# Expert mixture with tokens on the partitions in the down products, and the products issued ahead of the routing

## The reference, cut to the stage that is changed

The kernel computes four layers, each an attention part and a gating part. The change touches the gating part of layer 3 alone, a mixture of eight experts with the best two weighted per token. In the kernel's words, tokens are 2048 = BATCH x SEQ, the hidden size is 128, each expert has 512 inner units.

## Time and profile before

| what | before |
|---|---|
| median of 3 runs | 2995.31 us (2989.35 to 2996.79) |
| profiled execution | 2988.75 us, span 2987.0 us |
| TensorE busy, whole span | 2362.2 us (79%) |
| VectorE busy, whole span | 1835.7 us (61%) |
| ScalarE busy, whole span | 1490.1 us (50%) |
| stage of the mixture, 2704 to 2969 us: TensorE busy | the whole stretch |
| granted TensorE clock, 2674 to 2704 us | 0.50 |
| granted TensorE clock, 2770 to 2969 us | 1.00 |

### The profile page before, as it was taken

How to read it: one execution, slowest core, us unless ns; L and a number is a source line. 1 busy time by engine, 2 the same in 40 slices (tenths; PEclk the granted TensorE clock), 3 DMA queues, 4 the chain that set the end, 5 groups by cost and what they waited for, 6 DMA issues and landing times. The chain is left out here.

```text
span 2987.0 us, 46980 instructions
## 1 busy us (share of the span) xinstructions
PE 2362.2 (79%) x18323; PEld 968.0 (32%) x18426; DVE 1835.7 (61%) x3278; ACT 1490.1 (50%) x3040; POOL 228.2 (8%) x336
## 2 busy tenths in 40 slices
PE   5797888887876599886433556999999999858998
PEld 2463454435352233241222321222222222223333
DVE  4443766566664677526998248888888886323333
ACT  3354555445454367743000042777777777843333
POOL 2001211030301022200000020000000000000000
PEclk8999999989998699987555676999999999978999
DMA  3311000000001411000000011000000000010000
GB/s 115 69 34 57 1 1 1 1 29 1 1 1 43 135 23 23 12 29 1 3 3 3 2 65 49 12 1 12 12 12 12 1 12 1 1 57 0 0 1 14
DMA packets 33738, 63.46 MB, mean 21 GB/s; under 512 B 8172, under 2 KB 11669, under 8 KB 32365
## 3 DMA queue, kind: packets, MB, share of 16 engines
q1 hardware_dynamic: 33516, 60.45, 7.3%
HBM read 39.98 MB, written 19.92 MB: 20 GB/s over the span
## 5 line engine op out<-in xcount | busy, mean ns | idle before, releaser
L1170 ACT ACTIVATE arena<-psum 128x512 f32<-128x512 f32 (+1 forms) x1472 | 770.5, 593 | 302.2 <-PE psum L699 198.8
L1478 DVE TENSOR_REDUCE m_part<-psum 128x2 f32<-128x1024 f32 (+1 forms) x640 | 744.2, 1205 | 132.4 <-PE psum L666 114.2
L699 PE MATMUL psum<-arena 128*128 128x512 bf16 (+3 forms) x1593 | 454.2, 352 | 30.7 <-ACT arena L1170 11.5
L728 PE MATMUL psum<-arena 128*32 128x512 f32 (+3 forms) x3392 | 385.6, 538 | 19.3 <-ACT arena L1170 8.5
L666 PE MATMUL psum<-arena 24*128 24x512 bf16 (+4 forms) x1664 | 295.3, 370 | 64.6 <-DVE m_part L1478 28.6
L699 PEld LDWEIGHTS psum<-arena 128*128 128x128 bf16 x1696 | 131.4, 97 | 441.8 <-ACT arena L1170 292.6
L948 PE MATMUL psum<-arena 64*32 64x32 bf16 x6144 | 63.1, 190 | 180.9 <-issue 96.2
L1864 DVE TENSOR_TENSOR arena<-psum,arena 128x512 f32<-128x512 f32 x128 | 88.5, 692 | 184.2 <-ACT arena L1382 184.2
L1382 ACT ACTIVATE arena<-psum,arena 128x512 f32<-128x512 f32 x128 | 87.8, 687 | 170.3 <-PE psum L1030 170.3
L666 PEld LDWEIGHTS psum<-arena 24*128 24x128 bf16 (+1 forms) x1664 | 72.4, 92 | 284.2 <-issue 155.6
L1903 POOL TENSOR_TENSOR arena<-arena 128x512 f32<-128x512 f32 x64 | 112.3, 1754 | 649.9 <-DVE arena L1589 649.9
(11 more groups left out here) (250 smaller groups left out, 3346.0 us busy)
## 6 DMA issues: line engine op xcount, KB each, us to landing
parts<-arena SPq DMA_DIRECT2D x72, 256.0 KB, 3.3
arena<-parts SPq DMA_DIRECT2D x64, 192.0 KB, 5.6
arena<-parts SPq DMA_DIRECT2D x64, 96.0 KB
arena<-in_f_w SPq DMA_DIRECT2D x2, 2048.0 KB
arena<-arena SPq DMA_DIRECT2D x128, 4.0 KB
arena<-in_f_tab SPq DMA_DIRECT2D x1, 2048.0 KB
arena<-in_f_qk SPq DMA_DIRECT2D x2, 1024.0 KB
arena<-in_f_up SPq DMA_DIRECT2D x1, 2048.0 KB
```

Of the source, the lines that this page charges most:

```text
L699: mm = pe.matmul(dst[:, at:at + q1 - q0], keys_of(r, True, slot, c, slice(kt * P, (kt + 1) * P)), B.Q[a.key_rows(r, True), slot, c, base + ...
L728: mm = pe.matmul(dst[r, q0:q1], B.V[:, b, g, kt, r], p, start=first and k == 0, stop=last and k == len(segs) - 1, skip_group_check=True)
L1170: act.activation(B.PT[:, n % 8, 0:cols], bank[a.logit_banks[n % len(a.logit_banks)]][:, 0:cols], ACT.Exp, scale=a.scale) \
L1478: dve.tensor_reduce(row[:, h0:h1 + 1:h1 - h0], score_ring[r % 2].rearrange("p (r x) -> p r x", r=2)[:, :, 0:x1 - x0], AX_X, ALU.max).then_ ...
```

```diff
--- before.py
+++ after.py
@@ -357,9 +357,9 @@
         c.weights("f2", "f2_w")
         signs = c.f32(P)
         c = Carver()
-        c.weights("f3", "f3_wr", "f3_w1", "f3_b1", "f3_w2", "f3_b2", "f3_selw")
-        g3 = c.f32(4 * BL).rearrange("p (s t) -> p s t", s=4)
-        gw3 = c.f32(4 * BL).rearrange("p (s t) -> p s t", s=4)
+        c.weights("f3", "f3_wr", "f3_w1", "f3_b1", "f3_w2", "f3_b2")
+        g3 = c.f32(8 * BL).rearrange("p (s t) -> p s t", s=8)
+        mix3 = c.f32(TOK).rearrange("p (t d) -> p t d", t=TILES)
         wT3 = c.f32(TOK)
         r3 = [c.f32(TILES * E3).rearrange("p (t e) -> p t e", t=TILES) for _ in range(9)]
         v3 = [c.f32(TILES) for _ in range(5)]
@@ -438,7 +438,7 @@
         PREP["a3"], ATT["a3"], POST["a3"] = prep_events(rotated=False), tiled_events(A3), post_events(A3)
         LAM = Events("lam_", weight=1, prod=1, sum=1, exp=1, part=1, neg=1)
         MO = Events("pick_", logit=1, max=1, sub=1, exp=1, sum=1, inv=1, prob=1, top=16, idx=16, idxf=1, den=1, rden=1,
-                    o0=1, o1=1, m0=1, m1=1, w=1, wn=1, turn=4, wT=4, wb=32, h=128, gelu=128, gw=128, out=4, z=4)
+                    o0=1, o1=1, m0=1, m1=1, w=1, wn=1, turn=4, wT=4, h=128, gelu=128, gw=128, mix=128, out=4, z=4)
         POOLED = event("pool_step", 3)
         POOLED.n = 0
         counted_events = len(sems)
@@ -1009,43 +1009,55 @@
             for t in range(TILES):
                 mm = pe.matmul(bank[0][:, t * E3:(t + 1) * E3], xnT[:, t * P:(t + 1) * P], R["f3_wr"], start=True, stop=True)
             mm.then_inc(MO["logit"].sem, 1)
-            pe.wait_ge(*MO["wn"](1))
-            for n in range(BLOCKS):
-                for t in range(4):
-                    mm = pe.transpose(bank[1 + n % 2][0:E3, t * P:(t + 1) * P], r3[3][:, 4 * n + t, :], R["ident"][:, :])
-                mm.then_inc(MO["turn"].sem, 1)
-                pe.wait_ge(*MO["wT"](n + 1))
+            down_bank = [1, 2, 6, 7]
 
             def up(k):
                 n, i = divmod(k, 32)
                 ex, c = divmod(i, 4)
-                if c == 0:
-                    x = k // 4
-                    if x >= 2:
-                        pe.wait_ge(*MO["gw"](4 * (x - 1)))
-                    pe.matmul(bank[1 + x % 2], R["f3_selw"][:, ex, :], wT3[0:E3, blk(n)], start=True, stop=True) \
-                      .then_inc(MO["wb"].sem, 1)
                 if k >= 3:
                     pe.wait_ge(*MO["gelu"](k - 2))
                 pe.matmul(bank[3 + k % 3], R["f3_w1"][:, ex, c * P:(c + 1) * P], xnT[:, blk(n)], start=True, stop=True) \
                   .then_inc(MO["h"].sem, 1)
 
             def down(k):
-                n, i = divmod(k, 32)
-                ex, c = divmod(i, 4)
-                pe.wait_ge(*MO["gw"](k + 1))
-                if i == 0 and n >= 2:
-                    pe.wait_ge(*MO["z"](n - 1))
-                pe.matmul(bank[6 + n % 2], R["f3_w2"][:, ex, c * P:(c + 1) * P], gw3[:, k % 4, :], start=(i == 0), stop=False)
-                if i == 31:
-                    pe.matmul(bank[6 + n % 2], R["f3_b2"], wT3[0:E3, blk(n)], start=False, stop=True).then_inc(MO["out"].sem, 1)
+                x, c = divmod(k, 4)
+                if c == 0 and x >= 4:
+                    pe.wait_ge(*MO["mix"](4 * (x - 3)))
+                pe.wait_ge(*MO["gelu"](k + 1))
+                for t in range(4):
+                    mm = pe.matmul(bank[down_bank[x % 4]][:, t * P:(t + 1) * P], g3[:, k % 8, t * P:(t + 1) * P],
+                                   R["f3_w2"][:, x % E3, c * P:(c + 1) * P], start=c == 0 and t == 0, stop=c == 3, skip_group_check=True)
+                mm.then_inc(MO["gw"].sem, 1)
+
+            def turn(n):
+                pe.wait_ge(*MO["wn"](1))
+                if n >= 1:
+                    pe.wait_ge(*MO["z"](n))
+                for t in range(4):
+                    mm = pe.transpose(bank[0][0:E3, t * P:(t + 1) * P], r3[3][:, 4 * n + t, :], R["ident"][:, :])
+                mm.then_inc(MO["turn"].sem, 1)
+
+            def collect(n):
+                pe.wait_ge(*MO["wT"](n + 1))
+                pe.wait_ge(*MO["mix"](32 * (n + 1)))
+                pe.matmul(bank[0], R["f3_b2"], wT3[0:E3, blk(n)], start=True, stop=False, skip_group_check=True)
+                for t in range(4):
+                    mm = pe.matmul(bank[0][:, t * P:(t + 1) * P], mix3[:, 4 * n + t, :], R["ident"][:, :], start=False, stop=True,
+                                   skip_group_check=True)
+                mm.then_inc(MO["out"].sem, 1)
 
             for k in range(32 * BLOCKS):
                 up(k)
                 if k >= 2:
                     down(k - 2)
+                n, i = divmod(k, 32)
+                if i == 26:
+                    turn(n)
+                if i == 6 and n >= 1:
+                    collect(n - 1)
             down(32 * BLOCKS - 2)
             down(32 * BLOCKS - 1)
+            collect(BLOCKS - 1)
             barrier(pe, "f3")
             barrier(pe, "gate3")
             for n in range(BLOCKS):
@@ -1365,23 +1377,23 @@
 
             act.wait_ge(*MO["sub"](1))
             act.activation(r3[1], r3[0], ACT.Exp).then_inc(MO["exp"].sem, 1)
-            for n in range(BLOCKS):
-                act.wait_ge(*MO["turn"](n + 1))
-                act.activation(wT3[0:E3, blk(n)], bank[1 + n % 2][0:E3, :], ACT.Copy).then_inc(MO["wT"].sem, 1)
             weights_in(act, "f3")
 
             def result(n):
                 act.wait_ge(*MO["out"](n + 1))
-                act.activation(zT[:, blk(n)], bank[6 + n % 2], ACT.Copy).then_inc(MO["z"].sem, 1)
+                act.activation(zT[:, blk(n)], bank[0], ACT.Copy).then_inc(MO["z"].sem, 1)
 
             for k in range(32 * BLOCKS):
                 n, i = divmod(k, 32)
                 act.wait_ge(*MO["h"](k + 1))
-                if k >= 4:
-                    act.wait_ge(*MO["gw"](k - 3))
-                act.activation(g3[:, k % 4, :], bank[3 + k % 3], ACT.Gelu, bias=R["f3_b1"][:, i:i + 1]).then_inc(MO["gelu"].sem, 1)
+                if k >= 8:
+                    act.wait_ge(*MO["gw"](k - 7))
+                act.activation(g3[:, k % 8, :], bank[3 + k % 3], ACT.Gelu, bias=R["f3_b1"][:, i:i + 1]).then_inc(MO["gelu"].sem, 1)
                 if i == 8 and n >= 1:
                     result(n - 1)
+                if i == 28:
+                    act.wait_ge(*MO["turn"](n + 1))
+                    act.activation(wT3[0:E3, blk(n)], bank[0][0:E3, :], ACT.Copy).then_inc(MO["wT"].sem, 1)
             result(BLOCKS - 1)
             barrier(act, "f3")
             gate(3, zT)
@@ -1858,10 +1870,19 @@
             dve.wait_ge(*MO["w"](1))
             dve.wait_ge(*MO["rden"](1))
             dve.tensor_tensor(wn, o0, vrd.unsqueeze(2).broadcast_to(wide), ALU.mult).then_inc(MO["wn"].sem, 1)
-            for k in range(32 * BLOCKS):
-                dve.wait_ge(*MO["wb"](k // 4 + 1))
-                dve.wait_ge(*MO["gelu"](k + 1))
-                dve.tensor_tensor(gw3[:, k % 4, :], bank[1 + k // 4 % 2], g3[:, k % 4, :], ALU.mult).then_inc(MO["gw"].sem, 1)
+            dve.wait_ge(*MO["wn"](1))
+            for x in range(8 * BLOCKS):
+                n, e = divmod(x, E3)
+                dve.wait_ge(*MO["gw"](4 * (x + 1)))
+                for t in range(4):
+                    tile = 4 * n + t
+                    part = bank[[1, 2, 6, 7][x % 4]][:, t * P:(t + 1) * P]
+                    if e == 0:
+                        dve.tensor_scalar(mix3[:, tile, :], part, wn[:, tile, 0:1], None, ALU.mult).then_inc(MO["mix"].sem, 1)
+                    else:
+                        dve.wait_ge(*MO["mix"](4 * (x - 1) + t + 1))
+                        dve.scalar_tensor_tensor(out=mix3[:, tile, :], in0=part, scalar=wn[:, tile, e:e + 1], in1=mix3[:, tile, :],
+                                                 op0=ALU.mult, op1=ALU.add).then_inc(MO["mix"].sem, 1)
             barrier(dve, "f3")
             gate(3, sT)
             barrier(dve, "gate3")
@@ -2012,10 +2033,6 @@
     w["f3_b1"] = c(x["L3_ffn_b1"].reshape(32, P).T)
     w["f3_w2"] = c(x["L3_ffn_W2"].reshape(E3, D, 4, P).transpose(3, 0, 2, 1).reshape(P, E3, M3))
     w["f3_b2"] = x["L3_ffn_b2"]
-    selw = np.zeros((E3, E3, P), f)
-    for e in range(E3):
-        selw[e, e] = 1
-    w["f3_selw"] = selw
     return {k: c(v if v.dtype == bf else v.astype(f, copy=False)) for k, v in w.items()}
```

## The result

The kernel after takes 2948.86 us (median of 4 runs, 2944.21 to 2953.36), the kernel before 2994.13 us beside it (4 runs, 2989.35 to 2996.79). The ratio is 0.9847, with a 95% interval of 0.9831 to 0.9864: 45.3 us, or 1.5%, faster.

The account below looks back on a forecast made before the run. TensorE was taken as the bound where the change acts. The terms 14.3 + 33.6 - 4 - 2.5 - 1.5 = 39.9 us, taken from 2995.3, gave 2955.4 us, stated as 2956 us, with a range of 2944 to 2974 us.

Parts of the forecast that it names:

- bound by TensorE alone: Stage where the change acts: TensorE's up products have no idle time before them, while VectorE idles 184.2 us, waiting for gelu.
- The early start, 14.3 us: Between last logit product and loop: the wait for the routing goes, the loop starts at 2688.62 not 2702.89 us, saving 14.3 us.
- The routing runs beside the loop: Start of the loop: routing runs beside it, and four expert buffers give it far more time than it needs.
- The spreading product, 33.6 us: TensorE in the loop: 32 spreading products of 1.05 us each are removed, saving 33.6 us.
- The turned down product, a draw: Down product in the loop: eight passes with hidden weight loads take 0.73 to 0.87 us against 0.88, a draw.
- The warning that the loads of narrow passes would show: Down product: 1024 passes take 0.2 us, not 0.11; loop grows 92 us, total about 3048 us; slower by over 0.3%: 0.05.
- What was added, 8 us: Added in loop and at end: turning four blocks back 4 us, transposes 2.5 us, last VectorE additions 1.5 us.
- Turning the accumulated result back: Added work: turning four blocks back, some 1 us each, costs 4 us.
- The transposes: Added inside the loop: the transposes cost an estimated 2.5 us.
- The wait for VectorE's last additions: Very end of the stage: the last additions on VectorE add an estimated 1.5 us.

## Why the prediction was right

The prediction was 2956 us with a range of 2944 to 2974 us; measured were 2948.86 us. The stage of the mixture, from the start of its first logit product to the start of the last copy of its result, took 289.3 us before and 245.1 us after. The mechanism of the prediction holds: the loop of the stage was bound by TensorE without a gap, and the change took work off TensorE and let it start earlier. The main cause of the gain is the product that is gone, the one that spread each expert's weight over all partitions, once per expert and block: with 30 of these 32 products left out of the kernel before, and all other work kept, the stage became 37.4 us shorter. The second cause is the earlier start: with the loop put behind the routing again, the stage of the kernel after became 12.6 us longer. Together they outweigh what was added.

**Was the stage bound by TensorE alone?** The prediction said so, because the up products had no idle time before them. It was right. In the kernel without the spreading products VectorE still made all 128 multiplications of 512 columns, about 0.69 us each, and TensorE's products followed each other at 0.86 us. VectorE's 128 operations in the loop went from 692 ns to 344 ns each, and that is worth nothing here: VectorE was idle for most of the stage before and is so after. The longer ring of gelu results (8 slots in place of 4) was not tried alone; the sum below leaves 0.3 us without a cause.

**The early start, 14.3 us.** Right. The 14.3 us between the last logit product and the loop are gone. Putting the order back in the kernel after cost 12.6 us, the 14.3 us less the 1.8 us that the transposes take when they run inside the loop. The routing runs beside the loop as forecast: in the kernel after, VectorE has the weights ready 7.5 us into the loop and then waits 3.6 us for TensorE's first results.

**The spreading product, 33.6 us.** The mechanism was right, the size too small. The prediction took the length of the product, 1.05 us, and divided the rest of the 8.11 us between two spreading products by eight: 0.88 us for each other product. But the others take 0.86 us, and only the one directly behind the spreading product takes 1.06 us. The spreading thus cost 8.11 - 8 x 0.86 = 1.2 us, or 39 to 40 us for 32. The extra goes with its 8 rows: with the product made over 128 rows in the kernel before, its two operands being those of the next up product, it cost 0.86 us and the stage became 12.8 us shorter.

**The turned down product, a draw.** Nearly right. Each down product of 512 token columns, two wide passes, became eight passes of 128 columns. The prediction put the eight at 0.73 to 0.87 us, against 0.88 us for the old form. Eight narrow passes take 0.89 us, two wide ones 0.86 us. The lower bound came from counting passes in a window of 1 us, where passes that only reach into it are counted too; they start 0.11 us apart. With the wide form put back in the kernel after, the loop was 4.6 us shorter. The prediction compared with 0.88 us, and so this miss hides in the one before it, and that the two nearly cancel is luck: both together, an expert and block went from 8.115 to 7.007 us between two repeats, 32 x 1.108 = 35.4 us, where 33.6 us were forecast. The warning that the loads of narrow passes would show, at 0.2 us a pass, did not come true: a pass took 0.11 us.

The Trainium skill says in "TensorE: Matmul & The Clock Gate", section "LDWEIGHTS (loading the stationary operand)", that the time of a weight load goes by its columns and not its rows. The loads of this kernel agree: with 128 columns, 182 ns with 8 rows in the bias product, about 190 ns with 128 rows. The Trainium skill says on the same page, in the table of "Why this matters for your kernels", that a single product over 32 rows takes as long as one over 128. No run here shows a single product by itself; among 128-row products, one over 8 rows adds 1.2 us and one over 128 rows 0.86 us.

**What was added, 8 us.** A little less. Turning the accumulated result back after each block took 3 x (2.14 - 1.25) us inside the loop, where 1.25 us is what the bias product alone cost, and 1.1 us at the end: 3.8 us for a forecast of 4. The transposes took 4 x 0.44 = 1.8 us for 2.5. The wait for VectorE's last additions was 1.3 us for 1.5.

The sum by measured terms is 14.3 + 35.4 - 3.8 - 1.8 - 1.3 = 42.8 us, and the stage shows 44.2 us. Some 1.1 us of the rest is that the kernel before did more of its work at the granted clock of 0.50. The loop's first products there, in the chain of waits (start, length, engine, tile, line; the spreading, six passes of up products, the first down product):

```profile
2702.89 2.07 PE psum L1026 x2
2704.97 5.03 PE psum L1030 x6
2709.99 1.01 PE psum L1039 x2
```

From the loop's first product to its first down product it took 7.1 us, after 4.85 us, and one spreading at full clock is 1.2 of these 2.25 us; the down product took 0.15 us more than at full clock. The last 0.3 us are not assigned. Between 44.2 us in the stage and 45.3 us in the medians lies no more than the runs scatter.

Against the forecast gain of 39.9 us, the stage gained 4.3 us more: 1.8 us on the spreading and the turned product together, 1.1 us on what was added, 1.1 us on the clock, which the prediction did not count, and the 0.3 us.

## What to carry to other kernels

Where TensorE runs without a gap, look for products that only move or spread data, and let another engine with time to spare take their place as part of an operation it does anyway; here a scalar per partition did the work of 32 products once the tokens were on the partitions. Turning a product so that its result lands that way is cheap when the weight loads hide behind passes of 128 columns, but check it against rows of that very shape. Price a product by the distance between two repeats with and without it, not by its own length: what it does to its neighbour belongs to it.

## What the runs showed that was not expected

- A product with 8 rows among products with 128 rows costs 1.2 us of TensorE's time, with 128 rows 0.86 us. The profile shows where: in the kernel before, the first weight load of the 8-row product, and the first of the 128-row product behind it, start 0.76 us after the load before them ended; from one 128-row pass to the next it is 0.24 us. The rows below are of the timeline of weight loads of the kernel before (start, length, engine, line, idle before): the change to 8 rows and back, and, from an earlier stage, a change from 85 rows to 128.

```profile
2727.93 0.19 PEld L1039 LDWEIGHTS psum<-arena 128*128 128x128 f32 x1 [0.24 <-issue]
2728.88 0.29 PEld L1026 LDWEIGHTS psum<-arena 8*128 8x128 f32 x2 [0.76 <-issue]
2729.93 0.30 PEld L1030 LDWEIGHTS psum<-xnT,arena 128*128 128x128 f32 x2 [0.76 <-issue]
```

```profile
930.52 0.19 PEld L869 LDWEIGHTS psum<-arena 85*128 85x128 f32 x1 [0.24 <-issue]
930.95 0.19 PEld L861 LDWEIGHTS psum<-hT,arena 128*128 128x128 f32 x1 [0.24 <-issue]
```

  So at each change between 8 and 128 rows the load was not made under the pass before its own. Between 85 and 128 rows it was, and nothing was lost: a load keeps its 0.24 us there, and the passes start 0.43 us apart as all others of 512 columns do at full clock. Where between 8 and 85 rows the cost begins, and why, is not shown.

- Leaving the selection weights out of the load did not shorten the wait for the weights: the DMA piece ahead of the logit products is 11.06 us before and 11.14 us after. It now ends with another small tensor.

- Near the end of the stage TensorE pauses 1.3 us for VectorE's last additions. In three kernels the last eight passes, which turn the result back, then ran at different granted clocks: 1.10 us at 1.00 in the kernel after, 1.46 us at 0.70 with its early start taken back, 1.79 us at 0.56 with the down product put back in its wide form. Why it fell in some and not in others is not shown. The two rows are of windows of 1.5 to 2 us around those passes (start and end, length, busy time of PE, PEld, DVE, ACT, POOL, clock, DMA share, GB/s), first of the kernel with wide down products, then of the kernel after.

```profile
2921.00:2923.00 2.00, 1.91 (x9) 1.55 (x8) 0.00 (x0) 0.06 (x1) 0.00 (x0) 0.59 0.04 8
```

```profile
2929.00:2930.50 1.50, 1.25 (x9) 0.97 (x8) 0.00 (x0) 0.21 (x1) 0.00 (x0) 1.00 0.00 0
```

- The part of the kernel ahead of the stage, which no change touched, ended between 2678.16 and 2685.14 us in the profiled executions of the kernels after and the experiments. That scatter of 7 us is larger than what the turned product costs, and only distances inside the stage could show the latter.
